# A mixture-of-experts kernel on one core: the two expert passes unrolled tile by tile over a deeper, in-place row ring

### What is the reference?

```python
xn = layernorm(x)
s = haar_attention(xn)                   # q, v projections, Haar levels multiplied, inverse Haar, W_out
p = softmax(xn @ gate_W + gate_b); (p1, p2), (e1, e2) = top_k(p, 2)
o1 = relu(xn @ W1[e1] + b1[e1]) @ W2[e1] + b2[e1]        # 128 -> 256 -> 128, float32
boost = xn + 0.5 * o1
o2 = relu(boost @ W1[e2] + b1[e2]) @ W2[e2] + b2[e2]
f = layernorm(xn + p1 * o1 + p2 * o2) * gamma + beta
out = x + s * silu(f)
```

### Which lines change?

- The loops of both passes are written out: 39 tiles of straight code on each engine. Each engine reads its table entries for the whole pass at the pass's start, 32 and 7 in one go, instead of 8 in each turn.
- The buffers `row_in`, `row_out` and `place` (8 of each) become one ring of 16 rows that is loaded, changed in place and scattered from. A row is loaded again once its scatter has landed; the pairs of semaphores of the ring are shared by both passes.
- Slots and token numbers are written as integers when the rows are built, so VectorE's casts and copies of them in each tile (L1017, L1022, L1068) go. GpSimd's `sem_inc` for each tile goes.
- The wait for `hid` is carried by the first matmul of layer 2.

```diff
--- before.py
+++ after.py
-RING = 8
+RING = 16
+LOADED = 32
...
-NOWHERE = 1.0e6
+NOWHERE = 1000000
+W2_AT, TOK_AT, SLOT2_AT, W1_AT = P, P + 1, P + 2, P + 3
+ROW = 2 * P + 4
...
-        row_in = [sb(f"row_in_{j}", [P, ROW2]) for j in range(RING)]
-        row_out = [sb(f"row_out_{j}", [P, ROW2]) for j in range(RING)]
-        place = [sb(f"place_{j}", [P, 1], I32) for j in range(RING)]
+        row = [sb(f"row_{j}", [P, ROW]) for j in range(RING)]
...
+        ring_in = [sem(f"ring_in_{j}") for j in range(RING)]
+        ring_sent = [sem(f"ring_sent_{j}") for j in range(RING)]
+        def turns(k, t):
+            return k * len(range(t % RING, EXPERT_TILES, RING)) + t // RING
         class Pass:
             def __init__(self, k):
                 self.k = k
-                self.rows_in = [sem(f"p{k}_rows_in_{j}") for j in range(RING)]
-                self.sent = [sem(f"p{k}_sent_{j}") for j in range(RING)]
+                self.rows_in, self.sent = ring_in, ring_sent
...
-        def entries(eng, table, k, first, n):
+        def entries(eng, table, k, n):
             top = (E - 1) if table is table_expert else E * REG
             width = E if table is pad_at else TABLE
-            _, values = nc.values_load_multi_w_load_instructions(
-                table[0:1, bass.ds(first + k * width, n)], engines=[eng.engine], min_val=0, max_val=top,
-                skip_runtime_bounds_check_because="VectorE clamps every entry to this range")
+            values = []
+            for first in range(0, n, LOADED):
+                _, some = nc.values_load_multi_w_load_instructions(
+                    table[0:1, bass.ds(k * width + first, min(LOADED, n - first))], engines=[eng.engine],
+                    min_val=0, max_val=top,
+                    skip_runtime_bounds_check_because="VectorE clamps every entry to this range")
+                values.extend(some)
             return values
...
-        def tiles(eng, first, end, step, table=None, k=0, ahead=0):
-            def turn(t0, i, n):
-                loaded = []
-                def entry(j):
-                    if not loaded:
-                        loaded.extend(entries(eng, table, k, t0 + ahead, n))
-                    return loaded[j]
-                for j in range(n):
-                    step(t0 + j, i + (first + j) // RING, (first + j) % RING, lambda j=j: entry(j))
-            loops = (end - first) // RING
-            with eng.Fori(0, loops) as i:
-                turn(i * RING + first, i, RING)
-            rest = first + loops * RING
-            if rest < end:
-                turn(rest, loops, end - rest)
...
-                src, width = (rows1_dram, ROW1) if ps.k == 0 else (rows2_dram, ROW2)
-                def load_rows(t, turn, j, row):
-                    sp.dma_start(row_in[j][:, 0:width], src[bass.ds(row, P), :]).then_inc(ps.rows_in[j], 16)
                 sp.wait_ge(table_done, ps.k + 1)
-                first = entries(sp, table_row, ps.k, 0, RING)
+                first_row = entries(sp, table_row, ps.k, EXPERT_TILES)
                 if ps.k == 0:
                     for g in range(GROUPS):
...
                     sp.wait_ge(pads1, 16 * (E + 1))
                 else:
                     for j in range(RING):
-                        sp.wait_ge(passes[0].sent[j], 16 * len(range(j, EXPERT_TILES, RING)))
+                        sp.wait_ge(ps.sent[j], 16 * turns(1, j))
                     sp.wait_ge(pads2, 16 * (E + 1))
-                    sp.wait_ge(passes[0].row_read, EXPERT_TILES)
-                for t, row in enumerate(first):
-                    load_rows(t, 0, t, row)
-                def step(t, turn, j, row):
-                    row = row()
-                    sp.wait_ge(ps.row_read, t - RING + 1)
-                    load_rows(t, turn, j, row)
-                tiles(sp, RING, EXPERT_TILES, step, table_row, ps.k)
+                for t in range(EXPERT_TILES):
+                    j = t % RING
+                    if t >= RING:
+                        sp.wait_ge(ps.sent[j], 16 * turns(ps.k, t))
+                    if ps.k == 0:
+                        sp.dma_start(row[j][:, P:P + ROW1], rows1_dram[bass.ds(first_row[t], P), :])\
+                            .then_inc(ps.rows_in[j], 16)
+                    else:
+                        sp.dma_start(row[j][:, 0:ROW2], rows2_dram[bass.ds(first_row[t], P), :])\
+                            .then_inc(ps.rows_in[j], 16)
...
-                dst, width, last = (rows2_dram, ROW2, ROWS - 1) if ps.k == 0 else (z_dram, P, TOKENS - 1)
-                def step(t, turn, j, _):
+                for t in range(EXPERT_TILES):
+                    j = t % RING
                     pool.wait_ge(ps.row_done, t + 1)
-                    pool.sem_inc(ps.scattering, 1)
-                    pool.indirect_dma_start(
-                        out=dst[:, :], out_offset=bass.IndirectOffsetOnAxis(ap=place[j][:, 0:1], axis=0),
-                        in_=row_out[j][:, 0:width], in_offset=None,
-                        bounds_check=last, oob_is_err=False).then_inc(ps.sent[j], 16)
-                tiles(pool, 0, EXPERT_TILES, step)
+                    if ps.k == 0:
+                        at = row[j][:, P + SLOT2_AT:P + SLOT2_AT + 1].bitcast(I32)
+                        pool.indirect_dma_start(
+                            out=rows2_dram[:, :], out_offset=bass.IndirectOffsetOnAxis(ap=at, axis=0),
+                            in_=row[j][:, 0:ROW2], in_offset=None,
+                            bounds_check=ROWS - 1, oob_is_err=False).then_inc(ps.sent[j], 16)
+                    else:
+                        at = row[j][:, P + TOK_AT:P + TOK_AT + 1].bitcast(I32)
+                        pool.indirect_dma_start(
+                            out=z_dram[:, :], out_offset=bass.IndirectOffsetOnAxis(ap=at, axis=0),
+                            in_=row[j][:, 0:P], in_offset=None,
+                            bounds_check=TOKENS - 1, oob_is_err=False).then_inc(ps.sent[j], 16)
...
-                def layer2(t, j, expert, fresh=False):
-                    pe.wait_ge(ps.hid_sbuf, t + 1)
-                    if not fresh:
+                def layer2(t, expert):
+                    o = ps_o[t % 2][:, 0:P]
+                    if t >= 2:
                         pe.wait_ge(ps.o_read, t - 1)
-                    o = ps_o[j % 2][:, 0:P]
-                    for c in range(2):
-                        pe.matmul(o, cols(hid[j % 2], c), w2[:, bass.ds(expert * 2 * P + c * P, P)],
-                                  start=(c == 0), stop=False)
+                    pe.matmul(o, cols(hid[t % 2], 0), w2[:, bass.ds(expert * 2 * P, P)], start=True, stop=False)\
+                        ._wait_ge(ps.hid_sbuf, t + 1)
+                    pe.matmul(o, cols(hid[t % 2], 1), w2[:, bass.ds(expert * 2 * P + P, P)], start=False, stop=False)
                     pe.matmul(o, ones[:, :], b2[:, bass.ds(expert * P, P)],
...
-                first = entries(pe, table_expert, ps.k, 0, 4)
-                turn_rows(0, 0)
-                turn_rows(0, 1)
-                layer1(0, 0)
-                turn_rows(0, 2)
-                pe.wait_ge(prod_done, BEFORE if ps.k == 0 else BETWEEN)
-                for t in range(1, 3):
-                    layer1(t, t)
-                    turn_rows(0, t + 2)
-                    layer2(t - 1, t - 1, first[t - 1], fresh=True)
-                def step(t, turn, j, expert, ahead=True):
-                    layer1(t, j)
-                    if ahead:
-                        turn_rows(turn + (j + 2) // RING, (j + 2) % RING)
-                    layer2(t - 1, (j - 1) % RING, expert())
-                last = EXPERT_TILES - 2 - (EXPERT_TILES - 2 - 3) % RING
-                tiles(pe, 3, last, step, table_expert, ps.k, ahead=-1)
-                left = entries(pe, table_expert, ps.k, last - 1, EXPERT_TILES - last + 1)
-                for n, t in enumerate(range(last, EXPERT_TILES)):
-                    step(t, t // RING, t % RING, lambda n=n: left[n], ahead=t + 2 < EXPERT_TILES)
-                t = EXPERT_TILES - 1
-                layer2(t, t % RING, left[-1])
+                experts = entries(pe, table_expert, ps.k, EXPERT_TILES)
+                turn_rows(0)
+                turn_rows(1)
+                for t in range(EXPERT_TILES):
+                    layer1(t)
+                    if t + 2 < EXPERT_TILES:
+                        turn_rows(t + 2)
+                    if t == 0:
+                        pe.wait_ge(prod_done, BEFORE if ps.k == 0 else BETWEEN)
+                    else:
+                        layer2(t - 1, experts[t - 1])
+                layer2(EXPERT_TILES - 1, experts[-1])
...
-            def step1(t, turn, j, _=None, fresh=False):
-                a, b = row_in[j], row_out[j]
-                if not fresh:
-                    dve.wait_ge(ps.sent[j], 16 * turn)
+            for t in range(EXPERT_TILES):
+                r, eo = row[t % RING], ps_o[t % 2][:, 0:P]
```

(202 more changed lines are left out.)

1 line of the change is left out of this document (removed).

### What does the profiler show before the change?

How to read it: one execution, slowest core, us unless ns; L and a number is a source line. 1 busy time by engine, 2 the same in 40 slices (tenths; PEclk the granted TensorE clock), 3 DMA queues, 4 the chain that set the end, 5 groups by cost and what they waited for, 6 DMA issues and landing times.

```text
span 229.6 us, 5269 instructions
## 1 busy us (share of the span) xinstructions
PE 175.8 (77%) x1134; PEld 143.7 (63%) x1135; DVE 134.8 (59%) x731; ACT 136.1 (59%) x455; POOL 117.9 (51%) x124
## 2 busy tenths in 40 slices
PE   7846789999387968697897859868889698895800
PEld 2545689766076957686797449757779687652400
DVE  3898952775614434245355405867949577944890
ACT  2577832455255948569297537785929578684510
POOL 1005777777305656646366600575746557663730
PEclk9979655899859999889799967999979799999755
DMA  7996111157133444425242062353434433107951
GB/s 206 287 288 174 53 63 47 63 167 220 43 87 84 133 127 116 144 71 139 81 116 90 9 178 51 107 154 86 134 103 113 124 103 85 34 0 230 274 180 49
DMA packets 34871, 27.64 MB, mean 120 GB/s; under 512 B 5638, under 2 KB 32147, under 8 KB 34854
## 3 DMA queue, kind: packets, MB, share of 16 engines
q1 hardware_dynamic: 29750, 18.41, 30.7%
q0 software_dynamic: 4144, 8.50, 10.7%
q10 hardware_dynamic: 960, 0.55, 0.8%
HBM read 15.05 MB, written 13.77 MB: 125 GB/s over the span
## 4 chain that ended last, share of the span: by engine, by line
PE 25%; issue 24%; ACT 14%; DVE 13%; POOL 9%; DMA 7%; ACTq 3%; SPq 1%; POOLq 0%; DVEq 0%
PE bank L591 12%; PE bank L601 8%; POOL rows L435 7%; ACT hid L758 7%; ACT et L751 3%; DVE stats L817 3%; PE bank L584 2%; DMA row_in<-rows 2%; ACTq L301 2%; PE bank L537 1%; DMA x<-in_query 1%; DMA z<-z_by_token 1%; ACT w L749 1%; DVE moments L821 1%; DVE rows L836 1%
## 5 line engine op out<-in xcount | busy, mean ns | idle before, releaser
L601 PE MATMUL bank<-w_sb,hid 128*128 x312 | 54.9, 303 | 12.6 <-issue 11.7
L758 ACT ACTIVATE hid<-bank,w 128x128 f32<-128x128 f32 x156 | 50.0, 383 | 24.3 <-PE bank L591 24.0
L591 PE MATMUL bank<-et,w 128*128 128x128 f32 x312 | 58.1, 314 | 7.7 <-ACT et L751 7.5
L445 POOL DMA_INDIRECT z_by_token<-row_out,place x39 | 38.9, 998 | 35.6 <-DVE row_out L1060 25.0
L601 PEld LDWEIGHTS bank<-w_sb,hid 128*128 128x128 f32 x312 | 45.0, 208 | 16.7 <-issue 16.0
L445 POOL DMA_INDIRECT rows<-row_out,place x39 | 37.9, 972 | 32.7 <-DVE row_out L1022 27.9
L591 PEld LDWEIGHTS bank<-et,w 128*128 128x128 f32 x312 | 46.5, 214 | 12.1 <-ACT et L751 9.9
L435 POOL DMA_INDIRECT rows<-rows,slot x32 | 31.4, 980 | 27.4 <-DVE slot L890 18.2
L749 ACT ACTIVATE w<-w_all 128x258 f32 x78 | 34.3, 440 | 11.9 <-issue 11.9
L584 PE MATMUL bank<-consts_sb,row_in 128*128 128x128 f32 x78 | 23.4, 300 | 7.4 <-DMA row_in<-rows 7.3
L751 ACT ACTIVATE et<-bank 128x128 f32<-128x128 f32 x78 | 23.1, 296 | 9.1 <-PE bank L584 9.0
(11 more groups left out here) (111 smaller groups left out, 283.2 us busy)
## 6 DMA issues: line engine op xcount, KB each, us to landing
row_in<-rows SPq DMA_DIRECT2D x39, 129.0 KB, 2.1
row_in<-rows SPq DMA_DIRECT2D x39, 66.0 KB, 1.9
z<-z_by_token SPq DMA_DIRECT2D x8, 256.0 KB, 4.8
out<-z SPq DMA_DIRECT2D x8, 256.0 KB, 2.2
x<-in_query SPq DMA_DIRECT2D x3, 512.0 KB, 7.2
rows<-pad_sb SPq DMA_DIRECT2D x9, 129.0 KB, 3.1
w_all<-in_w SPq DMA_DIRECT2D x1, 1024.0 KB, 8.6
rows<-row_out,place POOLq DMA_INDIRECT x39, 2.7
```

The source lines that it names most:

```text
L445: pool.indirect_dma_start(out=dst[:, :], out_offset=bass.IndirectOffsetOnAxis(ap=place[j][:, 0:1], axis=0), in_=row_out[j][:, 0:width], in ...
L591: mm = pe.matmul(cols(ps_h[j % 2], c), cols(w1[j % 4], c), et[j % 2][:, :], start=True, stop=True)
L601: pe.matmul(o, cols(hid[j % 2], c), w2[:, bass.ds(expert * 2 * P + c * P, P)], start=(c == 0), stop=False)
L758: ins = act.activation(cols(hid[j % 2], c), cols(ps_h[j % 2], c), ACT.Relu, bias=w1[j % 4][:, H + c:H + c + 1])
```

### How long did it take before?

| | us |
|---|---|
| time, median of 3 runs (range) | 232.84 (231.13 to 233.01) |
| span of the profiled execution | 229.6 |
| PE busy | 175.8 (77%) |
| VectorE busy | 134.8 (59%) |
| ScalarE busy | 136.1 (59%) |
| GpSimd busy | 117.9 (51%) |
| chain that ended last, by engine | PE 25%, issue 24%, ACT 14%, DVE 13%, POOL 9%, DMA 7% |

### What was predicted before the run?

The prediction took GpSimd's scatter queues, 1.28 us a tile in both passes, to bound the kernel: 232.84 - 23.1 = 209.7 us, plus 1 us for late tiles, gives 210.7 us, range 206 to 218 us.

### Did it help?

The kernel now needs 9.6% less time.

| | before | after |
|---|---|---|
| time, median of 4 runs (range), us | 232.93 (231.13 to 233.93) | 210.2 (209.06 to 212.0) |
| ratio, 95% interval | | 0.9037 (0.8967 to 0.9106) |
| span of the profiled execution, us | 229.6 | 207.7 |
| PE / VectorE / ScalarE / GpSimd busy, us | 175.8 / 134.8 / 136.1 / 117.9 | 164.1 / 126.3 / 135.0 / 117.7 |
| "issue" in the chain that ended last | 24% | 12% |

The account below looks back on a forecast made before the run.

Parts of the forecast that it names:

- GpSimd's queue of scatters: Expert passes: both fall to GpSimd's 1.28 us a tile, 48.6 us each, saving 11.6 and 11.5 us, together 23.1 us.
- at each turn all engines stop to branch and to read 8 entries: Loop turns of both passes: feeders' surplus runs out and GpSimd waits, 1.91 us in one case; straight code removes the turns.
- The forecast's rival: Both passes: straight code stalls on instruction supply like the loops, about 236 us; chance of slower by over 1%, 0.02.
- the 3 us: Part of the case for about 236 us: upfront reads add 3 us on top of the 23.1 us spent again.
- Reading everything at the start was free: Pass starts: entries are read while engines wait for the first rows anyway, costing the path nothing.
- The casts and copies off VectorE count nothing: VectorE in the passes: removed casts shorten it, but it isn't the limit inside a turn, so nothing is counted.
- The deeper ring covers the longer hold: Row buffers: each is free only when its scatter has landed, and the deeper ring covers that longer hold.
- The added microsecond: Start of a pass: 1 us added for tiles that arrive late while the engines fill up.

### Why was the prediction right?

**What was forecast and what came.** The forecast was 210.7 us (206 to 218); the kernel took 210.2 us against 232.93 us before. It rested on GpSimd's queue of scatters: 1.28 us each when nothing holds it up, 38 intervals in each of two passes. That held. Pass 0 went from 60.20 to 48.55 us (forecast 48.6) and pass 1 from 60.06 to 49.34 us (forecast 48.6).

**The main cause.** The gain comes from the register reads of the expert table that PE and ScalarE no longer make in each group of 8 tiles. Without these reads, with the hardware loops and everything else as before (and the same few experts' weights for most tiles), the kernel took 209.1 us: 0.909 of the time before (interval 0.901 to 0.917), where the whole change gives 0.904 (0.897 to 0.911). A read of 8 entries in mid-pass took about 2 us on PE (1.94 to 2.25 us) and 1.75 to 1.98 us on ScalarE, and it stopped the engine. In the kernel before PE's read cost 2.43 us of its time and ScalarE's 1.31 us, at different tiles, and PE paid both, since it waits for ScalarE. A turn then takes 8 x 1.11 + 2.43 + 1.31 = 12.6 us (12.9 measured from 84.20 us on) where GpSimd needs 8 x 1.28 = 10.2 us. The one after it, in which PE starts at half clock after the stop, took 13.5 us. GpSimd ran dry two or three times in each turn of pass 0.

**A step of the reasoning that was wrong.** The forecast said that at each turn all engines stop to branch and to read 8 entries, and so gave the gain to straight code. Only PE, ScalarE and SyncE read entries; VectorE and GpSimd loop without a read. And the branch stops nobody: with loops kept and reads gone PE's tiles follow each other every 1.11 us across the turn. Straight code with the reads left in groups of 8 took 224.4 us, by its ratio 2.5% or 5.7 us less than before. It is worth something only beside the reads. The same read of 2.25 us then starts 0.3 us before the start of the last bias matmul ahead of it instead of 0.3 us after, and PE's interval at its read was 2.77 us instead of 3.54. PE also came back at half clock after one of the eight reads instead of four. What delays the start of the read in a loop isn't shown by any run. That the sum came out right in spite of this is no accident: it was worked out from what GpSimd needs with no stop at all, and the change takes the reads away together with the loops, so it didn't need to know which of the two made the stops. The Trainium skill (Runtime: NRT & Kernel Launch, Instruction fetch mechanics) says that a taken branch to a target outside the window already fetched stalls for instruction fetch, and that kernels prefer to be unrolled for that. No such stall is seen at the turns of these loops; no run shows whether their targets lay outside that window.

**The danger that was named didn't come.** The forecast's rival was that straight code stalls for instructions as often as the loops did, with 3 us of reads at the start on top, for about 236 us. In straight code PE's tiles start every 1.11 us throughout pass 0. No row stood behind the 3 us; the longest read at the start of a pass took 2.54 us, and it was off the path.

**Do the reads add up?** Within a turn, yes. With ScalarE's reads gone and PE's kept, a turn took 11.4 us where it had taken 12.9 us. The kernel took 223.3 us, by its ratio 3.1% or some 7 us less than before. Without both reads it is 9.1%, some 21 us, so some 14 us hang on PE's reads, with the half clock that follows some of them. A kernel without PE's reads alone wasn't run; this split is by difference.

**Reading everything at the start was free, as forecast.** The last reads start at 115.7 us, the rows of pass 1 land at 123.1 us, and the first scatter of each pass comes no later than before (69.48 us against 69.69 us; 14.35 us after the last one of pass 0 against 14.43).

**The casts and copies off VectorE count nothing, as forecast.** With loops and reads changed but the two buffers of 8, the casts and the copies kept, the passes took 48.57 and 49.61 us, the same as after within 0.3 us. That kernel took 212.0 us (ratio 0.9207, interval 0.9096 to 0.9317, against 0.9037, 0.8967 to 0.9106 for the whole change). Between the profiled executions the difference lies in the first stage, where PE ran at half clock from 10 to 14 us and the first scatter of pass 0 came 2.6 us late. The expert passes, where the casts, the copies and the ring are used, lie behind it; why the clock was lower isn't shown.

**The deeper ring covers the longer hold, as forecast, and the hold is longer than one row's.** It saves nothing by itself, yet the in-place rows can't do without it: the changed kernel took 263.9 us with 8 rows and 221.9 us with 10. A row is given back when its scatter has landed. In pass 1 that scatter waits, by the order of the program, for the rows five tiles further on: PE transposes tile t+3 before layer 2 of tile t, and VectorE finishes tile t after it has mixed tile t+2. So R buffers let R - 5 tiles share one round of load, compute and scatter of 7.4 to 7.8 us: 94.3 us a pass at 8, 59.6 us at 10. One such round, followed in the chain of waits with 10 rows, took 8.0 us. At 16 it is an estimated 7.8 / 11 = 0.7 us a tile, well under GpSimd's 1.28 us. With the old pair of buffers the load didn't wait for the tile's own scatter, because the input row was free once VectorE had read it.

**The added microsecond.** I had added 1 us for tiles that come late at the start of a pass. There were none in the kernel after. The tail from last scatter to end took 0.76 us more, and pass 1 took 0.8 us more because some scatters took 1.0 to 1.1 us instead of 0.97. The reason was wrong, and that the size came out about right is luck.

### What carries over to other kernels?

Find the engine that is slowest with nothing in its way, multiply its interval by the number of tiles, and compare with the stretch; the difference is what can be had, whatever holds it up. Look for register reads inside a busy stretch, and try reading the table entries that steer a tile before the pass, while engines wait for data anyway; in this kernel it mattered far more than whether the code is a loop. Before buffers are merged into rows that are changed in place, count how many tiles ahead, in program order, the release of a row looks: the ring needs that many rows, and on top as many as tiles go by in one round of load, compute and store. Here that is 5 + 7.8 / 1.28 = 11.1, so an estimated 12 rows.

### What did the runs show of the hardware?

- A register read of 8 entries of a table took 1 us or less on SyncE (median 0.57 us), but 1.94 to 2.25 us on PE and 1.75 to 1.98 us on ScalarE in the middle of a pass. The shortest reads on PE and ScalarE, of 4 entries and of 1, took 0.34 and 0.29 us. The Trainium skill (DMA: Bandwidth & Descriptors, Latency and other measured facts) gives a floor of about 600 ns for such a load; SyncE's median lies near it, the shortest reads of all three engines (0.53 us on SyncE) lie under it. Up to 32 entries in one read took PE 2.54 us at the most. One large read is hardly dearer than one of 8 in mid-pass.
- Turns of hardware loops of 8 tiles on every engine left PE's pace (1.11 us a tile) and GpSimd's (1.28 us) untouched when PE and ScalarE read nothing in them, with SyncE's reads kept.
- A PE that had stopped for 1.91 us was granted 0.50 of its clock (1.2 GHz) for the next 3.2 us, then 1.00 again; after an earlier stop of 2.11 us it kept 1.00. PE's tiles start 2.13 us apart after four of the eight reads in the loops of the kernel before (at 97.09, 110.64, 168.19 and 181.81 us).
- A scatter of 128 rows took GpSimd 0.97 us, with 0.30 us before the next: 1.28 us, the same for both passes' rows. In pass 1 some took 1.0 to 1.1 us.
